# Two layers of graph attention on eight cores: identity turns on TensorE at two places between the layers, and the first stackings joined per pair of heads

## What was changed

1. The four separate transfer counts of the first stackings (one for each head) become the counts per pair of heads that later stackings use. The scores of a pair's first head wait until both heads are stacked. SyncE issues the four Q transfers of a pair and then the two K transfers of its first head; ScalarE issues the two K transfers of the second head.
2. The first V projection is done whole before the first scores, not half before and half after them.
3. `keep_warm(n)`: n turns of the identity matrix by itself into a PSUM bank that nothing reads at that time. Twelve come after the last output products and before the first `sums`, eight after `sums(4, 5)` and before the last node scores. They wait for nothing.

```diff
--- before.py
+++ after.py
@@ -340,7 +340,6 @@
         s_qkl = sem("qk_low_made")
         s_vl = sem("v_low_made")
         s_kst = [sem(f"k_stacked{p}") for p in range(FT)]
-        s_first = [sem(f"first_parts_stacked{h}") for h in range(H)]
         s_qst = [sem(f"q_stacked{p}") for p in range(FT)]
         s_bv = sem("bv_on_all_columns")
         s_bias = sem("biases_made")
@@ -444,8 +443,7 @@
 
         def k_part(engine, tg, p, e, k):
             src = parts_of(("K", tg, p))[D * e:D * e + D, 1, k, :].rearrange("p (c n) -> p c n", c=2)
-            engine.dma_start(k16[D * k:D * k + D, 2 * tg:2 * tg + 2, 2 * p + e, :],
-                             src).then_inc(s_kst[p] if tg else s_first[2 * p + e], DMA)
+            engine.dma_start(k16[D * k:D * k + D, 2 * tg:2 * tg + 2, 2 * p + e, :], src).then_inc(s_kst[p], DMA)
 
         @block.sync
         def _(sp):
@@ -473,22 +471,8 @@
                 sp.wait_ge(s_qkl, QK.index(("K", tg, p)) + 1)
                 for e in range(2):
                     for k in range(2):
-                        k_part(sp, tg, p, e, k)
-
-            def q_parts(g, p, e):
-                for k in range(2):
-                    sp.dma_start(q16[D * k:D * k + D, g % 2, :, 2 * p + e, :],
-                                 parts_of(("Q", g, p))[D * e:D * e + D, 0, :, :]
-                                 ).then_inc(s_qst[p] if g else s_first[2 * p + e], DMA)
-
-            def stack_first(p):
-
-                sp.wait_ge(s_qkl, QK.index(("Q", 0, p)) + 1)
-                q_parts(0, p, 0)
-                sp.wait_ge(s_hi, 2 * p + 2)
-                k_part(sp, 0, p, 0, 0)
-                q_parts(0, p, 1)
-                k_part(sp, 0, p, 1, 0)
+                        if tg or e == 0:
+                            k_part(sp, tg, p, e, k)
 
             def stack_q(g, p):
 
@@ -496,7 +480,9 @@
                 if g >= 2:
                     sp.wait_ge(s_s0, PER_G * (g - 1))
                 for e in range(2):
-                    q_parts(g, p, e)
+                    for k in range(2):
+                        sp.dma_start(q16[D * k:D * k + D, g % 2, :, 2 * p + e, :],
+                                     parts_of(("Q", g, p))[D * e:D * e + D, 0, :, :]).then_inc(s_qst[p], DMA)
 
             def store_a(g):
                 sp.wait_ge(s_ar, g + 1)
@@ -515,7 +501,8 @@
             load_adj(1)
             load_xt(1)
             for p in range(FT):
-                stack_first(p)
+                stack_q(0, p)
+                stack_k(0, p)
 
             def load_later(s):
 
@@ -905,12 +892,10 @@
 
             def scores0(k):
                 g, c, h = unit(k)
-                if k < H:
-                    pe.wait_ge(s_first[h], 4 * DMA)
-                elif c == 0:
-                    pe.wait_ge(s_qst[h // 2], 4 * DMA * g)
-                elif g == 0 and c % 2 == 0:
-                    pe.wait_ge(s_kst[h // 2], 4 * DMA * (c // 2))
+                if c == 0:
+                    pe.wait_ge(s_qst[h // 2], 4 * DMA * (g + 1))
+                if g == 0 and c % 2 == 0:
+                    pe.wait_ge(s_kst[h // 2], 4 * DMA * (c // 2 + 1))
                 if k >= 2:
                     pe.wait_ge(s_cl, k - 1)
                 for j in range(2):
@@ -947,13 +932,11 @@
                     pe.wait_ge(s_wk, DMA)
                 side(job)
             pe.wait_ge(s_wv, DMA)
-            side(("V", 0, 0), 0, 2)
+            side(("V", 0, 0))
             pe.wait_ge(s_setup, 6)
             for k in range(UNITS):
                 scores0(k)
-                if k == 0:
-                    side(("V", 0, 0), 1, 2)
-                elif k in PIECE_AT:
+                if k in PIECE_AT and k:
                     if PIECE_AT[k][0][0] == "K":
                         pe.wait_ge(s_xt[PIECE_AT[k][0][1]], DMA)
                     side(*PIECE_AT[k])
@@ -994,6 +977,10 @@
                 last.then_inc(s_o1, 1)
 
 
+            def keep_warm(n):
+                for _ in range(n):
+                    nc.tensor.transpose(ps[:, 3, 0:P], ident[:, :], ident[:, :])
+
             def sums(m0, m1):
                 for m in range(m0, m1):
                     sums1(m)
@@ -1004,6 +991,7 @@
             last_outputs(0, 1)
             for two in range(2):
                 last_outputs(1, two)
+            keep_warm(12)
             sums(0, 1)
             for f in range(FT):
                 side(("T2", NG - 2, f))
@@ -1017,6 +1005,7 @@
             for f in range(FT):
                 side(("T2", NG - 1, f))
             sums(4, 5)
+            keep_warm(8)
             side(("AB", NG - 1, 0))
             side(("Wh", NG - 1, 0), 0, 2)
             side(("max", 0, 0))
@@ -1049,11 +1038,9 @@
                         before = 0
                     elif before == 0:
                         before = -1
-                    if before == 0:
-                        for e in range(2):
-                            act.wait_ge(s_first[e], 4 * DMA)
-                    elif before >= 2:
-                        act.wait_ge((s_qst, s_kst)[s][before % 2], 4 * DMA * (before // 2))
+                    if before >= 0:
+
+                        act.wait_ge((s_qst, s_kst)[s][before % 2], 4 * DMA * (before // 2 + 1))
                     nc.scalar.activation(parts_of(job)[:, s, 0, :], o, ACT.Identity,
                                          bias=b_qkv[:, s, i:i + 1]).then_inc(s_hi, 1)
 
@@ -1083,8 +1070,8 @@
             def stack_first_k(p):
 
                 act.wait_ge(s_qkl, QK.index(("K", 0, p)) + 1)
-                for e in range(2):
-                    k_part(act, 0, p, e, 1)
+                for k in range(2):
+                    k_part(act, 0, p, 1, k)
 
             def exp0(k):
                 act.wait_ge(s_cl, k + 1)
```

## The program it belongs to

```python
# layer 0: chunked attention, 4 heads of 64, softmax within each chunk of 256 keys
q, k, v = heads(x @ Wq.T + bq), heads(x @ Wk.T + bk), heads(x @ Wv.T + bv)
scores = einsum('bhnd,bhjcd->bhnjc', q, kc) / sqrt(64)
scores = where(mask == 0, -10, clip(scores, -10, 10))
ctx = einsum('bhnjc,bhjcd->bhnd', softmax(scores, -1), vc)
out = layernorm(ctx @ Wo.T + bo + x) * gamma + beta
x = layernorm(x + out)
# layer 1: graph attention, 4 heads of 64
Wh = (x @ W).reshape(8, 2048, 4, 64)
e = leaky_relu(s_src[:, :, None, :] + s_dst[:, None, :, :], 0.2)
alpha = softmax(where(adj != 0, e, -inf), axis=2)
x = layernorm(x + elu(einsum('bijh,bjhd->bihd', alpha, Wh)))
```

## The kernel as it stood

| what | value |
| --- | --- |
| three runs | 577.21 us median (576.36 to 579.11) |
| profiled execution | 576.34 us, span of its slowest core 574.5 us |
| cores 0 to 3, spans and granted clock | 572.9 (0.984), 572.8 (0.977), 573.2 (0.978), 570.4 us (0.992) |
| cores 4 to 7, spans and granted clock | 574.3 (0.977), 574.5 (0.978), 574.0 (0.981), 574.5 us (0.981) |
| granted clock of core 3 from 389 to 396 us | 1.00 |
| busy, slowest core | PE 504.5 (88%), DVE 480.9 (84%), ACT 467.3 (81%), POOL 291.0 us (51%) |
| chain that ended last | PE 49%, DVE 19%, ACT 17%, issue 9%, DMA 3% |

### Its profile

How to read it: one execution, slowest core, us unless ns; L and a number is a source line. 1 busy time by engine, 2 the same in 40 slices (tenths; PEclk the granted TensorE clock), 3 DMA queues, 4 the chain that set the end, 5 groups by cost and what they waited for, 6 DMA issues and landing times.

```text
span 574.5 us, 21552 instructions; the slowest of 8 cores (570.4 to 574.5 us)
## 1 busy us (share of the span) xinstructions
PE 504.5 (88%) x9166; PEld 418.7 (73%) x9166; DVE 480.9 (84%) x899; ACT 467.3 (81%) x931; POOL 291.0 (51%) x199
## 2 busy tenths in 40 slices
PE   3899999889877799879899978698999989999982
PEld 2677777567555468657667656597999989999981
DVE  1678988889899888899889898594989788999975
ACT  1488888798888797889997979757998989898693
POOL 0266556588998968998968896541000000000101
PEclk9999999999999899999999998898999999999997
DMA  7631424531323222123231131110021332100013
GB/s 201 177 118 52 134 75 121 120 105 51 102 74 103 84 76 66 49 76 110 77 105 46 40 41 36 38 39 2 5 58 41 78 92 40 39 22 22 5 39 110
DMA packets 32367, 41.13 MB, mean 72 GB/s; under 512 B 2768, under 2 KB 20880, under 8 KB 32272
## 3 DMA queue, kind: packets, MB, share of 16 engines
q1 hardware_dynamic: 30720, 38.97, 25.1%
q10 hardware_dynamic: 1552, 0.79, 0.5%
HBM read 29.23 MB, written 4.23 MB: 58 GB/s over the span
## 4 chain that ended last, share of the span: by engine, by line
PE 49%; DVE 19%; ACT 17%; issue 9%; DMA 3%; POOL 2%; SPq 1%; DVEq 0%; POOLq 0%; ACTq 0%
PE ps L987 12%; PE ps L937 10%; PE ps L918 8%; PE ps L992 7%; DVE room L1482 7%; ACT room L1091 5%; ACT room L1183 4%; PE ps L848 4%; PE ps L805 4%; ACT ps L1131 3%; DVE room L1536 3%; DVE edge L1298 2%; PE ps L809 2%; DMA room<-room 2%; DVE room L1507 2%
## 5 line engine op out<-in xcount | busy, mean ns | idle before, releaser
L622 POOL TENSOR_TENSOR room<-room 128x1024 f16<-128x1024 f32 x111 | 215.2, 1946 | 84.6 <-ACT room L1091 84.5
L937 PEld LDWEIGHTS ps<-room 128*128 128x128 bf16 (+1 forms) x4096 | 140.2, 99 | 61.3 <-issue 38.9
L1091 ACT ACTIVATE room<-room,consts 128x1024 f32<-128x1024 f32 x128 | 149.4, 1167 | 42.7 <-DVE room L1482 41.6
L987 PE MATMUL ps<-room 128*128 128x130 bf16 (+3 forms) x2048 | 167.4, 213 | 11.4 <-DVE room L1536 11.1
L937 PE MATMUL ps<-room 128*128 128x65 bf16 (+1 forms) x4096 | 146.9, 195 | 31.9 <-DVE room L1507 27.7
L1482 DVE SCALAR_TENSOR_TENSOR room<-ps,clip_hi 128x1024 f32<-128x1024 f32 x128 | 155.1, 1212 | 17.3 <-PE ps L918 15.6
L1183 ACT ACTIVATE room<-adj_in,ab 128x1024 bf16<-128x1024 f32 (+1 forms) x144 | 141.3, 1047 | 15.2 <-DVE room L1536 12.8
L987 PEld LDWEIGHTS ps<-room 128*128 128x128 bf16 x2048 | 130.2, 98 | 13.7 <-issue 7.0
L992 PE MATMUL ps<-room,edge 128*128 128x65 bf16 x1504 | 134.2, 194 | 0.0
L918 PE MATMUL ps<-room 128*128 128x512 f16 x512 | 133.2, 383 | 1.0 <-DMA room<-room 1.0
L992 PEld LDWEIGHTS ps<-room,edge 128*128 128x128 bf16 x1504 | 116.0, 97 | 0.0
(11 more groups left out here) (120 smaller groups left out, 479.0 us busy)
## 6 DMA issues: line engine op xcount, KB each, us to landing
adj_in<-adjT SPq DMA_DIRECT2D x32, 512.0 KB, 4.1
room<-room SPq DMA_DIRECT2D x32, 128.0 KB, 2.5
adj_in<-a_scratch SPq DMA_DIRECT2D x16, 256.0 KB, 4.3
xt_wh<-xT SPq DMA_DIRECT2D x4, 512.0 KB, 7.0
xk<-x SPq DMA_DIRECT2D x4, 512.0 KB, 5.5
x_scratch<-xk SPq DMA_DIRECT2D x4, 512.0 KB, 3.3
xt_wh<-x_scratch SPq DMA_DIRECT2D x4, 512.0 KB, 3.8
room<-room SPq DMA_DIRECT2D x28, 64.0 KB, 2.4
```

The source lines that it names most:

```text
L622: nc.gpsimd.tensor_tensor(probs_lo[:, k % LOWS, :, :], probs[:, k % PROBS, :, :], probs_hi[:, k % PROBS, :, :], ALU.subtract).then_inc(s_l ...
L937: last = nc.tensor.matmul(ps[:, context_bank(k), t * DV:t * DV + width], p[:, slot, j, t * P:t * P + P], v[:, c, h, j, :], start=(j == 0 a ...
L987: last = nc.tensor.matmul(o[:, 0:DX if both else DV], g_bufs[:, m % 4, tok], w[:, h, jt, 0:DX if both else DV], start=first, stop=False, s ...
L1091: nc.scalar.activation(probs[:, k % PROBS, :, :], probs[:, k % PROBS, :, :], ACT.Exp, scale=0.125, bias=consts[:, 0:1]).then_inc(s_e0, 1)
```

## Timing with the edit

The kernel needs nearly the same time, 0.47% less.

The changed kernel takes 574.67 us (median), the kernel before, run beside it, 578.03 us: ratio 0.9953, 95% interval 0.9941 to 0.9965, so 2.7 us of 577 us are gained. The medians are of all executions, while ratios leave out those in which a die ran at a clearly lower clock; so the gain is read from the ratio and not from the two medians, which lie 3.4 us apart. In the profiled executions the cores end between 568.0 and 572.5 us, where they ended between 570.4 and 574.5.

What follows compares the result with a forecast made beforehand. Two places were taken to decide: the stacking transfers into the first scores, and TensorE between the layers, its clock falling after stands. 577.2 + 0.4 (start) - 1.0 (turns) = 576.6 us, range 574.0 to 578.5.

Steps and rivals of the forecast that it cites:

- likeliest case of within 0.5%: Whole kernel: time within 0.5% of before, chance 0.74; faster by over 0.5% had 0.18, slower 0.08.
- the start, charged +0.4 us: Stacking transfers into the first scores: pair there near 20.7 us, VectorE's first clip 0.9 us later, second 0.5; cost +0.4 us.
- the joined waits: First scores: with one semaphore per pair, head 0's scores also wait for head 1's parts, there near 20.7 us.
- The turns, charged -1.0 us: TensorE's two stands between the layers: turns fill about 1.6 and 1.1 us, sparing perhaps half of the clock's falls; -1.0 us.
- Half of 3.4 us, the forecast's own figure: Behind TensorE's two stands: lowered clock costs about 1.7 us each; turns spare perhaps half of the falls.
- what VectorE's residual and norm were to hide: Between the layers: part of the turns' gain hidden by VectorE's residual and norm chain, leaving -1.0 us in all.
- The strongest case to the other side: Both stands and start: turns hold the clock up on every core, 3.4 us comes back, start costs nothing; 573.8 us.

## Afterwards

### Why the time lay in the range though the start came out the other way

**The outcome.** 576.6 us was forecast, 574.0 to 578.5 with a likeliest case of within 0.5%; the kernel took 574.67 us, 0.47% less than before (0.35 to 0.59%). The forecast gain was 0.6 us and the measured one 2.7 us, so the range held by its width: it reached down to 574.0 for a case that did not come about. Two causes made the gain. TensorE's clock fell less between the layers: the turns alone gave a ratio of 0.9969 (0.9947 to 0.9991), some 1.8 us. And VectorE's second edge (the second chunk's part of the adjacency matrix, made bf16) no longer waited behind GpSimd at the start: the paired stackings and V's new place alone gave 0.9981 (0.9964 to 0.9998), some 1.1 us. The first was forecast at 1.0 us, too small by 0.6 to 0.8; the second was forecast as a loss of 0.4 us.

**Step that failed: the start, charged +0.4 us.** The reasoning followed the transfers and TensorE: the first scores would come about 0.9 us later, TensorE would be where it was after head 1, the second clip would come 0.5 us later. All of that came true, counted from the first product and as mean of the cores: the scores start 1.0 us later, the second V projection starts at the same time to 0.1 us, and the second clip ends 0.4 us later. One count in it was wrong without harm: it had SyncE issue six transfers in place of seven before the pair is whole. In the trace of before SyncE issues two, one, two and one, six, as now (four and two), and ScalarE two in both; only which K pieces go by which queue changed. The pair was forecast to land at 20.7 us and landed at 20.6 on the slowest core, once its 0.9 us later start is taken off. The reasoning stopped one instruction short. The next thing in VectorE's line is the edge of the second chunk, and in the trace of before it took 2.07 us where the first edge of the same shape had taken 0.70. That row was in the chain of work that ended last (start, duration, what):

```profile
22.62 1.23 DVE room L1482
23.84 1.98 DVE edge L1298
25.83 0.61 DVE room L1307
26.44 0.14 issue
26.57 1.10 PE ps L805 x4
```

The K projection behind it had stood 1.40 us for VectorE, so up to that much each tenth on the edge was a tenth for TensorE. GpSimd had begun its first low part (of a unit's exponentials, what their f16 form leaves over) 0.37 us ahead of the edge. In the changed kernel the two clips run without a gap and the edge starts 0.22 us ahead of GpSimd: 0.68 us, 1.4 us less, and the first context product comes 0.9 us sooner, not 0.4 later. GpSimd's low part in turn takes longer when it is the second to start, by 0.3 us on every core. Before, core 5, and after, core 1:

```profile
23.39 1.89 POOL L622 TENSOR_TENSOR room<-room 128x1024 f16<-128x1024 f32 x1 [21.39 <-ACT room L1091]
...
25.17 2.22 POOL L609 TENSOR_TENSOR room<-room 128x1024 f16<-128x1024 f32 x1 [23.17 <-ACT room L1078]
```

That it is this collision and not TensorE's order was shown by holding back GpSimd's first low part until the edge was made, in the kernel before: the edge took 0.68 us on all cores, the first context product came 1.37 us sooner, and the kernel took 0.9974 of before (0.9952 to 0.9995). Part of that time may not be the start's: over its executions this kernel also lost less to the clock, 9.3 us against 11.1, for a reason that is not shown.

The Trainium skill, page "SBUF — State Buffer", section "Who interferes with whom", says of VectorE and GpSimd: "Issue order, not op shape, decides who blocks." The traces agree: the same edge took 2.07 us when it started 0.37 us behind and 0.68 us when it started 0.22 us ahead, and GpSimd's low part took 1.89 us when it was first and 2.22 us when it was second.

**V's place and the pairing.** The prediction took the joined waits as what counts. With V whole ahead of the scores and the stackings left per head the edge was free too, and the first context product came at 20.14 us after the first product; with the pairing added it came at 20.73, without either at 21.60. So at the start V's place brings the gain and the pairing takes half a microsecond of it back. In the time of the whole kernel the pairing's cost is not told from nothing: 0.9952 without it and 0.9953 with it when the turns are in, 0.9965 and 0.9981 when they are not, with intervals that overlap.

**The turns, charged -1.0 us.** Right in kind: TensorE waits twice between the layers, and they fill part of each stand, 3.87 to 2.52 us and 1.81 to 0.91 us on the slowest cores; nothing waits for them, and they spare part of the falls. The loss to the clock (length times one less the granted clock, mean of the cores) went from 2.24 to 1.03 us in the first stretch, from layer 1's first sums to its fifth tile's, and from 2.33 to 1.69 us in the second, from the last node scores to the end of the products with W1; alone the turns gave 1.8 us with an interval of 0.5 to 3.1, by the stretches 1.6. Over all executions counted, turns alone brought the whole kernel's loss from 11.1 to 8.4 us. Half of 3.4 us, the forecast's own figure, is 1.7; it went down to 1.0 by what VectorE's residual and norm were to hide, and that term was too large: of the 1.85 us of loss that were spared, 1.59 us came back as time. The 3.4 us was one core's loss; the mean of the cores was 4.6 us, so a spared share of 40% was still more than the half of 3.4. The share of the second place is the less certain: in one execution each, four kernels without turns lost 1.5 to 2.3 us there, three with eight turns 1.3 to 1.7.

**Why only part.** The lowered clock did not set in at the stand but some microseconds behind its start, and at other points on each core: before, 2.5 to 4.2 us behind the start of the first stand, 2.2 to 4.4 us behind that of the second. The four cores where it came soonest (2.5 to 2.8 and 2.2 to 2.4 us) lost 2.8 and 3.4 us, the others that fell 1.6 to 1.7 us each time. So a shortened stand spares some cores and not others. Three of eight cores kept 1.00 through the first stretch; in the second every core still fell once. That it is the stand shows when more of it is filled: with 28 and 13 turns in the kernel before, which leave 0.84 us and nothing of the two stands on core 3, all eight cores kept 1.00 in both, the time from the first sums to the end of the products with W1 was 23.4 us in place of 26.7, and the kernel took 0.9941 of before (0.9921 to 0.9960) with the old start. A stand does not always bring a fall: one core before kept 1.00 behind 1.81 us of it.

The Trainium skill, page "TensorE: Matmul & The Clock Gate", section "Part 4: PE-mode transpose", says that the transpose mode does not count as busy in the way that matmuls do. The 28 and 13 turns here, f32 turns of the identity, held a granted clock of 1.00 on all eight cores, where without them all eight fell in the first stretch and seven in the second. The traces do not tell in which mode these turns ran; if it was that one, the measurement decides against the page.

**The strongest case to the other side** was put at 573.8 us: all falls spared and a free start. Neither came about. A gain at the start that no term of the forecast held stood in for the falls that stayed, and by that luck the time came within 0.9 us of it.

### What to carry to other kernels

When a change shifts the start of an engine's work, look at the next two instructions of VectorE and GpSimd in the trace: one that takes three times what its twin of the same shape takes may be held up by the other engine. Here 0.6 us in the order undid it. Against falls of TensorE's clock fill the stand nearly whole: here 1.3 of 3.8 us and 0.9 of 1.8 us filled spared 1.85 of 4.6 us of loss, and 3.1 of 3.8 us and the whole second stand filled spared all of it. The slowest core counts, and it tends to be one that still fell: over the changed kernel's executions the slowest core lost 11.0 us to the clock and the mean core 8.3. A merge of several waits into one holds back the first of what they released, here the first scores by half a microsecond, so time each part of a mixed change on its own.

### What the runs showed that was not expected

- The order of two engines within 0.6 us (the edge 0.37 us behind GpSimd or 0.22 us ahead of it) was worth 1.4 us to VectorE; undone by itself, it brought the kernel to 0.9974 of before (0.9952 to 0.9995), 1.5 us, of which a part may be the clock's.
- Turns of the identity kept TensorE's granted clock at its upper level: 41 of them, 4.8 us of otherwise idle time, took away 2.2 + 2.3 us of loss to the clock per core.
- Sixteen node scores of eight columns, 1.92 us, brought no fall of the clock when TensorE had been busy right up to them.
- Edits at the start, which leave the length of the two stands as it is, still moved the loss to the clock over the executions: 11.1 us before, 9.3 with GpSimd held back, 9.6 with V whole, 10.5 with V whole and the pairing. Why is open.
